# Splitting the second layer's weights on ScalarE and VectorE, two half blocks in each of eight tiles

### What is the reference?

```python
edge_index = jnp.stack([src, dst])
h = jnp.maximum(_layernorm(x, axis=-1), 0.0)
x = x + L0(h)      # support = h @ W0; segment_sum(support[src] * edge_weight, dst)
h = jnp.maximum(_layernorm(x, axis=-1), 0.0)
x = x + L1(h)      # (h @ W1.T + b), summed over edges and self loops with 1/sqrt(deg) norms
```

### What was edited?

ScalarE writes the high part straight from the unscaled block in one scaled pass, and the pass that scaled the block in place is gone. The low part is now made by VectorE (scaled block minus high part, in one instruction) and no longer by GpSimd. Tiles 4 to 11 take two half blocks each instead of four in each of tiles 4 to 7. On VectorE they stand behind the one-hots of the tile and ahead of the other shared work (`support_share`, `chunk_one_hots`, `own_select`, `further`). The load of the rows of tiles 12 to 15 stays in tile 7; the loads of tiles 16 to 19 and the memset ahead of the last one move to tile 11. The stores of the window quads are issued ahead of those of the weights.

```diff
--- before.py
+++ after.py
@@ -316,7 +316,6 @@
         xt_in = [sem(f"xt_in{s}") for s in range(2)]
         x1_out = [sem(f"x1_out{s}") for s in range(2)]
         w1_in = sem("w1_in")
-        wtmp_ready = sem("wtmp_ready")
         whi_ready = sem("whi_ready")
         wlo_ready = sem("wlo_ready")
         w_out = [sem(f"w_out{s}") for s in range(2)]
@@ -404,7 +403,7 @@
         X1_GROUPS = tuple((4 * g, 4) for g in range(4)) + ((16, 3),)
         STEP0 = 4
         W1_FROM = 4
-        W1_AT = {t: tuple(range(4 * (t - W1_FROM), 4 * (t - W1_FROM) + 4)) for t in range(W1_FROM, W1_FROM + 4)}
+        W1_AT = {t: (2 * (t - W1_FROM), 2 * (t - W1_FROM) + 1) for t in range(W1_FROM, W1_FROM + KD)}
         MOMENTS_AT = {4: 4, 8: 5}
         ROW_AT, HOTS_AT, SELECT_AT, TABLE_AT = 5, 6, 9, 16
         OWN_AT = {7: (0, 0), 8: (0, 1), 10: (1, 0), 11: (1, 1), 12: (2, 0), 13: (2, 1), 14: (3, 0), 15: (3, 1)}
@@ -475,15 +474,16 @@
                                        a_rows[q][bass.ds(td * P, P), k0 * P:k1 * P]).then_inc(a_in[e][j], 16)
 
             for w in range(PQ):
+                if w > 0:
+                    store_quad(w - 1, (w - 1) % 2)
                 for g in W1_AT.get(w + STEP0, ()):
                     store_w1(g)
+                if w + STEP0 == W1_FROM + KD // 2 - 1:
+                    load_x(4)
                 if w + STEP0 == max(W1_AT):
-                    load_x(4)
                     load_x(5)
                     sp.wait_ge(pad_done, 1)
                     sp.dma_start(h[0:LAST, T - 1, :], x[(T - 1) * P:N, :]).then_inc(x_in[6], 16)
-                if w > 0:
-                    store_quad(w - 1, (w - 1) % 2)
                 if w + STEP0 == TABLE_AT + 1:
                     sp.wait_ge(own_ready, len(OWN_AT))
                     sp.wait_ge(table_ready, 2)
@@ -719,14 +719,6 @@
             for t in range(STEP0, T):
                 if t + 2 < T:
                     h_left(t + 2)
-                for g in W1_AT.get(t, ()):
-
-                    pool.wait_ge(whi_ready, g + 1)
-                    pool.tensor_tensor(wstage[:, g % 2, 1, :], w_nat[:, g // 2, (g % 2) * H:(g % 2 + 1) * H],
-                                       wstage[:, g % 2, 0, :], ALU.subtract).then_inc(wlo_ready, 1)
-                if t == max(W1_AT):
-                    pool.wait_ge(wlo_ready, 2 * KD)
-                    pool.memset(h[:, T - 1, :], 0.0).then_inc(pad_done, 1)
                 w = t - STEP0
                 if w < PQ:
                     if w + 1 < PQ:
@@ -736,6 +728,9 @@
                         own_step(PRE_STEPS, 0)
                     if w > 0:
                         sum_counts(w - 1, (w - 1) % 2)
+                if t == max(W1_AT):
+                    pool.wait_ge(wlo_ready, 2 * KD)
+                    pool.memset(h[:, T - 1, :], 0.0).then_inc(pad_done, 1)
             with pool.Fori(PQ // 2, QB // 2 - 1) as i:
                 for s in range(2):
                     own_step(i * 2 + s + 1 + PRE_STEPS - PQ, 1 - s)
@@ -1035,6 +1030,13 @@
                                                ALU.mult, ALU.subtract).then_inc(win_evac, 1)
                 dve.wait_ge(win_evac, n + 1)
                 nc.vector.tensor_tensor(a_stage(s)[:, 1], a_stage(s)[:, 1], a_stage(s)[:, 2], ALU.add).then_inc(win_lo, 1)
+
+            def split_left(g):
+
+                dve.wait_ge(whi_ready, g + 1)
+                nc.vector.scalar_tensor_tensor(wstage[:, g % 2, 1, :], w_nat[:, g // 2, (g % 2) * H:(g % 2 + 1) * H],
+                                               scale_of[:, 0:1], wstage[:, g % 2, 0, :],
+                                               ALU.mult, ALU.subtract).then_inc(wlo_ready, 1)
 
             def support_share(w):
                 if w in MOMENTS_AT:
@@ -1149,6 +1151,8 @@
                     hots_of(w, 1, 2)
                 sup_left(w + STEP0 - 1)
                 hots_of(w, 2, 8)
+                for g in W1_AT.get(w + STEP0, ()):
+                    split_left(g)
                 support_share(w)
                 if w + STEP0 == HOTS_AT:
                     chunk_one_hots()
@@ -1357,11 +1361,8 @@
             def split_block(g):
 
                 part = w_nat[:, g // 2, (g % 2) * H:(g % 2 + 1) * H]
-                act.activation(part, part, ACT.Copy, scale=sc[:, 12:13]).then_inc(wtmp_ready, 1)
-
                 need(act, w_out[g % 2], 16 * (g // 2))
-                act.wait_ge(wtmp_ready, g + 1)
-                act.activation(wstage[:, g % 2, 0, :], part, ACT.Copy).then_inc(whi_ready, 1)
+                act.activation(wstage[:, g % 2, 0, :], part, ACT.Copy, scale=sc[:, 12:13]).then_inc(whi_ready, 1)
 
             def std(g):
                 t0, n = X_GROUPS[g]
```

### Where does the old version spend its time?

The page is one execution under the profiler, slowest core; times in us unless marked ns, Lnnn a source line. Parts: engine busy times, 40 slices in busy tenths (PEclk is TensorE's granted clock), DMA queues, the critical chain, the costliest instruction groups (busy, mean ns, idle before and its releaser), DMA issues.

```text
span 1555.2 us, 24669 instructions
## 1 busy us (share of the span) xinstructions
PE 1463.3 (94%) x7584; PEld 772.6 (50%) x7585; DVE 943.6 (61%) x1710; ACT 450.6 (29%) x883; POOL 296.6 (19%) x576
## 2 busy tenths in 40 slices
PE   2887899998999999999999999699999999999999
PEld 2444455554555555445445454245545546546445
DVE  6785776475777866566556552699356355455442
ACT  5655534441222222223223221454003002002000
POOL 3133532341332233222222220000000000000000
PEclk9998989999999999999999999899999999999999
DMA  7201231134667788788778885832403304305102
GB/s 295 109 14 54 81 115 26 23 65 95 141 145 155 158 176 171 164 179 175 173 163 174 175 178 149 332 101 94 146 1 117 122 1 133 106 1 157 30 1 79
DMA packets 414319, 185.63 MB, mean 119 GB/s; under 512 B 379592, under 2 KB 396508, under 8 KB 414184
## 3 DMA queue, kind: packets, MB, share of 16 engines
q1 hardware_dynamic: 329704, 157.82, 39.8%
q10 hardware_dynamic: 84480, 26.22, 6.8%
HBM read 76.45 MB, written 77.11 MB: 99 GB/s over the span
## 4 chain that ended last, share of the span: by engine, by line
PE 83%; DVE 5%; issue 3%; DMA 3%; ACT 3%; DVEq 1%; SPq 1%; POOL 1%; POOLq 0%; ACTq 0%
PE pair L1690 27%; PE pair L1785 21%; PE pair L1841 13%; PE pair L1581 11%; PE pair L1593 7%; DMA wstage<-c_scratch 1%; PE pair L1645 1%; PE pair L1564 1%; DMA slots<-c_scratch 1%; DVE slots L971 1%; DVE slots L974 1%; DVE slots L975 1%; DVE slots L969 0%; SPq L474 0%; DMA a_scratch<-area 0%
## 5 line engine op out<-in xcount | busy, mean ns | idle before, releaser
L1690 PE MATMUL pair<-h,area 128*128 128x512 f16 x2400 | 547.9, 382 | 1.8 <-issue 1.8
L1690 PEld LDWEIGHTS pair<-h,area 128*128 128x128 f16 x2400 | 235.4, 98 | 258.2 <-issue 11.1
L1785 PE MATMUL pair<-area,h 128*128 128x500 f16 x1600 | 340.4, 375 | 6.7 <-DVE h L1228 6.7
L1785 PEld LDWEIGHTS pair<-area,h 128*128 128x128 f16 x1600 | 155.6, 97 | 190.8 <-issue 9.7
L716 POOL TENSOR_TENSOR deg_acc<-deg_acc,area 128x320 f32<-128x320 f32 x160 | 142.3, 889 | 406.5 <-ACT area L1344 406.5
L1841 PE MATMUL pair<-wmat,area 128*125 128x512 f16 x960 | 209.0, 380 | 0.0
L1342 ACT ACTIVATE area<-pair 128x320 f32<-128x320 f32 x160 | 70.0, 438 | 429.8 <-PE pair L1593 424.3
L1593 PE MATMUL pair<-slots 128*128 128x240 f16 x1124 | 150.2, 273 | 41.3 <-DVE slots L975 24.1
L1841 PEld LDWEIGHTS pair<-wmat,area 128*125 128x125 f16 x960 | 131.1, 137 | 75.1
L1593 PEld LDWEIGHTS pair<-slots 128*128 128x128 f16 x1124 | 110.7, 100 | 92.1 <-DVE slots L975 34.8
L1034 DVE SCALAR_TENSOR_TENSOR area<-pair,area 128x320 f16<-128x320 f32 x160 | 78.1, 488 | 122.1 <-ACT area L1344 121.0
(11 more groups left out here) (247 smaller groups left out, 1221.2 us busy)
## 6 DMA issues: line engine op xcount, KB each, us to landing
c_scratch<-area ACTq DMA_DIRECT2D x160, 160.0 KB, 2.9
a_scratch<-area SPq DMA_DIRECT2D x320, 80.0 KB, 2.4
xt<-in_x SPq DMA_DIRECT2D x19, 512.0 KB, 3.9
x_scratch<-xt SPq DMA_DIRECT2D x19, 512.0 KB, 3.6
xt<-x_scratch SPq DMA_DIRECT2D x20, 448.0 KB
out_x<-xt SPq DMA_DIRECT2D x19, 448.0 KB
wstage<-c_scratch SPq DMA_DIRECT2D x17, 500.0 KB, 4.4
slots<-c_scratch SPq DMA_DIRECT2D x17, 500.0 KB, 4.8
```

Of the source, the lines that this page charges most:

```text
L1690: last = pe.matmul(sum_pair(e)[:, half * H:(half + 1) * H], wts(e)[:, q, k, :], hpart(k, r)[:, half * H:(half + 1) * H], start=k == q == r ...
L1785: ins = pe.matmul(sums_of(c, f), hpart(k, q)[:, f * P:(f + 1) * P], counts, start=first and q == 0, stop=last and q == 1, skip_group_check ...
```

### How long did it take before?

| what | value |
|---|---|
| time, median of 3 runs | 1560.62 us (1558.65 to 1561.41) |
| the profiled execution | 1557.0 us, span 1555.2 us |
| PE busy in the span | 1463.3 us, 94% |
| DVE, ACT, POOL busy | 943.6, 450.6, 296.6 us |
| 98 to 215 us (tiles 4 to 8 and the start of 9) | PE 92.56 of 117 us at granted clock 0.88; DVE 82.85, ACT 52.32, POOL 49.30 us |
| 238 to 355 us (tiles 11 to 19) | PE 117.00 of 117 us at clock 1.00; DVE 70.17 us |
| GpSimd's subtraction of a half block (L725) | 16 times, mean 1268 ns in 100 to 420 us |
| ScalarE's passes over a half block (L1360, L1364) | 16 times each, 710 and 630 ns |

### What did the forecast say?

TensorE was taken to bound the whole kernel (94% busy), waiting in tiles 4 to 8 for VectorE. Gains of 11.3 us less losses of 4.9 us left 6.4 us: 1560.6 - 6.4 = 1554.2 us, range 1549 to 1560.5 us.

### What happened to the run time?

New time over old: 0.9957, so close to no change.

The changed kernel took 1552.45 us (median of 5 runs, 1551.45 to 1555.33) against 1560.62 us (1558.65 to 1561.41): 8.2 us less, ratio 0.9957, 95% interval 0.9946 to 0.9967. The forecast was 1554.2 us.

A forecast was written before the change was run, and what follows sets the result against it.

The forecast's parts named there:

- 11.3 us of gain: Tiles 6 and 8: 3.1 and 2.2 us in tile 6, 3.1 us in tile 8, 2.9 us from TensorE keeping its clock.
- 4.9 us of loss: Splits in tile 4, 1.4 us; delayed selection in tile 9, 2.5 us; late load of the last rows, perhaps 1 us.
- matmuls at a lower clock: Tiles 6 and 8: with fewer gaps TensorE keeps its clock and its matmuls run faster, 2.9 us gained for both.
- the 3.75 us gap inside tile 6: TensorE's wait while VectorE's passes ran long beside GpSimd's subtractions; 2.2 of the 3.75 us were to come back.
- the first gap: Tile 8: VectorE's 4.80 us wait for fields goes, but its two splits precede the one-hots; 3.1 us gained.
- a loss of 1.4 us for two splits: Tile 4: VectorE's two splits stand before the further windows, 1.4 us lost.
- The splits' delay of tile 9: Tile 9: the splits delay the selection, which already held the next one-hots back, 2.5 us lost.
- The late load of the last rows: Moments of the last rows wait for a load issued in tile 11, perhaps 1 us lost.

### Why the change made the kernel faster, and where the forecast of its terms failed

The time of a tile is here the distance from TensorE's 16 transposes in it (its mark) to those in the next tile. A kernel "with the bounds" is one in which three register loads are checked at run time against a range; the bounds cost the kernel before 2.2 us (1562.90) and the changed one 7.3 us (1559.78).

**The main cause.** The split of the second weights stood in front of VectorE's one-hots. GpSimd did its subtractions ahead of the fields that the one-hots are built from, so the fields came late; and while GpSimd subtracted, VectorE's own passes ran long. The change ended both in tile 6, and the late fields in tile 8: TensorE's time from mark to mark fell from 23.24 to 14.54 us and from 26.17 to 17.22 us, 17.65 us together. By the traces it gained 20.0 us in tiles 4, 6 and 8 and gave back 16.2 us in tiles 9, 10, 11 and 13; the medians say 8.2 us net, 1560.62 to 1552.45. Before the change, GpSimd's last subtractions ahead of the fields of tile 6, and the passes of VectorE beside its subtractions in tile 6:

```profile
144.97 1.16 POOL L725 TENSOR_TENSOR wstage<-h,wstage 128x512 f16<-128x512 f32 x1 [1.56 <-ACT wstage L1364]
146.31 1.15 POOL L725 TENSOR_TENSOR wstage<-h,wstage 128x512 f16<-128x512 f32 x1 [0.17 <-ACT wstage L1364]
...
154.04 2.39 POOL L670 TENSOR_TENSOR agg_s<-h,agg_s 128x1024 f16<-128x1024 f32 x1
156.38 2.96 POOL L725 TENSOR_TENSOR wstage<-h,wstage 128x512 f16<-128x512 f32 x2
...
154.36 2.62 DVE L971 TENSOR_TENSOR slots<-iota_r,fbuf 128x1024 f16<-128x1024 f16 x1
156.90 1.43 DVE L974 TENSOR_TENSOR slots<-slots,fbuf 128x640 f16<-128x640 f16 x1
158.25 1.43 DVE L975 TENSOR_TENSOR slots<-slots,fbuf 128x640 f16<-128x640 f16 x1
```

**What the forecast had right.** It said that TensorE waits in these tiles for one-hots, that these wait for GpSimd's fields behind the chain of four half blocks, and that passes of VectorE ran long beside GpSimd's subtractions; it gave 1554.2 us, and 1552.45 were measured. With GpSimd's row subtraction (the low parts of a tile of rows, 128x1024) and two weight subtractions (5.3 us) beside them, three passes that take 0.68, 0.48 and 0.48 us took 5.5 us. The Trainium skill's page "SBUF — State Buffer", section "SBUF: two separate sides", says that VectorE and GpSimd share one pair of ports as an exclusive lock: a VectorE instruction with two inputs in SBUF and a GpSimd instruction that reads SBUF exclude each other, and whichever begins first holds the pair for its whole instruction. The trace agrees: a pass that began 0.02 us ahead of GpSimd's row subtraction took 0.48 us, one that began 0.31 us behind it took 2.41 us and ended 0.34 us after the subtraction did.

**Neither part of the change does it alone.** Of the kernels with the bounds (before 1562.90 us, after 1559.78), the spread over eight tiles with the subtractions left on GpSimd ahead of the fields took 1565.62 us, and the move to VectorE and one pass of ScalarE with four half blocks in each of four tiles took 1562.81 us. In tile 6 the spread alone went from 24.12 to 19.49 us, since the fields came in time; with the work off GpSimd as well it was 14.53 us, since the passes of VectorE that TensorE waited for were short again. Four half blocks on VectorE put it behind ScalarE and the stores that free the two slots, and tile 4 rose to 34.29 us.

**The order is enough; the engine need not change.** With the spread, and GpSimd's subtractions moved behind the fields, the kernel took 1556.99 us, 8.6 us less than with the same subtractions ahead of them. That is 2.8 us below the median of the change with the bounds, which is within the noise. So the gain does not need the work to leave GpSimd. Where the subtractions stand ahead of the fields the engine does count: with the same spread, 1565.62 us on GpSimd and 1559.78 on VectorE.

**The gain is not robust.** With the bounds in both kernels the change is worth 3.1 us by the medians and 0.12% by the ratios, and the intervals overlap. Tiles 6 and 8 gained there too (24.12 to 14.53 and 26.82 to 21.18 us), but tiles 9 and 10 took 14.6 us back. In tile 8 of the kernel before, with and without the bounds, and of the changed one with them, a pass of VectorE runs into GpSimd's row subtraction, which the change leaves where it is. Without the bounds the changed kernel missed that meeting by 0.02 us, and 1.7 us of its gain in tile 8 rest on it.

**Terms that were mis-sized.** The forecast summed 11.3 us of gain and 4.9 us of loss; the traces show 20.0 and 16.2. The net came near because both were too small, which is luck and no merit of the sum: 6.4 us were forecast, the traces show 3.8 and the medians 8.2.

- Tiles 6 and 8 were counted at 11.3 us with the clock (3.1 + 2.2 and 3.1 us, and 2.9 us for matmuls at a lower clock) and measured 17.65. All of the 3.75 us gap inside tile 6 went, not 2.2 us of it. In tile 8 the first gap went whole, 3.99 us and not 3.1, and the gap behind the next step went from 2.77 to 1.04 us, which was not counted; with the bounds it was 3.10 us, and the tile 21.18 instead of 17.22 us. The gaps come to 12.6 us; the other 5.0 us, counted at 2.9, are matmuls that ran faster. The granted clock rose from 0.89 to 0.96 in 165 to 210 us.
- Tile 4 was counted as a loss of 1.4 us for two splits ahead of the further windows (a loop for windows whose edges do not fit the fixed steps). That gap did grow, from 4.12 to 5.26 us, but the tile gained 2.37 us in all: without GpSimd's weight subtractions beside them two passes of VectorE took 0.48 and 0.68 us instead of 1.44 and 1.63, the gap behind them fell from 2.73 to 0.86 us, and the 12 matmuls at the end of the tile took 4.03 us instead of 4.88.
- The splits' delay of tile 9 and of the selection in it (VectorE's passes that choose windows from table products of TensorE) was counted at 2.5 us and measured 11.7: 5.89 in tile 9, 5.80 in tile 10. The step that was missed is in tile 8: VectorE works in order, and the splits stand ahead of the moments (the sums for mean and variance) of four tiles of rows. Before, VectorE did these moments in the time in which it waited for the table products; now it waits in front of the split, and the moments come late. VectorE in tile 8, before:

```profile
200.54 4.84 DVE L791 BATCH_NORM_STATS2 stats<-h 128x6 f32<-128x512 f32 x8 [0.50 <-DMA h<-in_x]
...
208.64 0.23 DVE L1101 TENSOR_SCALAR area<-area 128x288 uint16<-128x288 f16 x1 [2.59 <-ACT area L1437]
```

and after:

```profile
189.84 1.41 DVE L1037 SCALAR_TENSOR_TENSOR wstage<-h,sc,wstage 128x512 f16<-128x512 f32 x2 [6.94 <-ACT wstage L1365]
191.18 4.84 DVE L786 BATCH_NORM_STATS2 stats<-h 128x6 f32<-128x512 f32 x8
```

With the moments put ahead of the splits, tile 9 took 13.66 instead of 20.94 us and the kernel 1553.89 instead of 1559.78 us (both with the bounds).

- In tile 10 TensorE waits behind the selection, whose first instruction came 3.2 us after the table products of tile 9 began their copy against 0.7 us before (ScalarE's copy at 207.51 us, VectorE's first selection at 210.69; before 221.04 and 221.78), and behind a pass of VectorE of 2.25 us beside the row subtraction. The first of these was foreseen, at 2.5 us; what the two cost together, 5.80 us, was not.
- The late load of the last rows was counted at 1 us and measured 4.35 in tile 13. VectorE in tile 12, after:

```profile
258.14 4.85 DVE L786 BATCH_NORM_STATS2 stats<-h 128x6 f32<-128x512 f32 x8 [6.66 <-DMA h<-in_x]
```

In the same kernel with the bounds tile 13 lost only 1.28 us: there the moments began 5.6 us ahead of the mark of tile 13, and 4.1 us ahead of it without the bounds.

**What stays open.** The traces place 3.8 us in this stage where the medians differ by 8.2. The execution profiled before was 3.6 us below its median and that profiled after 2.0 us above. Much of what differs from run to run lies behind the stage: from its end to the end of the kernel took 1189.3 us in the trace of before, 1189.9 after, and 1190.3 to 1195.5 in the six kernels with bounds, though the edits leave that part alone but for the bounds; the three of them with 1194.7 us and more are those whose profiled run was 3.3 to 4.2 us above its median. Why it varies is not shown, so the 4.4 us between the two figures are not placed. The bounds cost the changed kernel 7.3 us by the medians, and 5.3 us inside the first stage by the traces (263.45 to 268.79). Two things were not run: four half blocks in each of four tiles with the subtractions behind the fields, which would tell whether the spread is needed at all, and the later row loads and the new order of the stores by themselves.

### What carries over to other kernels?

Ask of every piece of side work what stands behind it in its engine's stream, and what it waits for: here the same subtractions on the same engine cost 8.6 us more ahead of the fields than behind them, and 1.4 us of splits on VectorE cost 5.9 us more with 5 us of moments queued behind their wait than with the moments first. Put side work last in its slot, behind all that is ready earlier. A gain that rests on two engines not meeting within some tenths of a microsecond is fragile: measure it again after any small change beside it.

### What did the runs show of the hardware that was not expected?

- A one-hot pass of VectorE (two f16 operands in SBUF, 128x640) took 0.48 us by itself and 2.41 us when it began 0.31 us after a GpSimd subtraction of 128x1024, with f32 and f16 operands, that took 2.38 us: it ended 0.34 us after that did. An instruction of VectorE with one operand in PSUM and one in SBUF (L879) ran beside the like subtraction in the changed kernel in its usual time, 1.28 us for two.
- Run-time bounds on a register load that is done once in each quad on ScalarE, and in rare loops on the others, cost 2.2 us in one kernel and 7.3 us in the other. The work on the engines is the same. The largest move inside the stage, 4.0 us in tile 8, comes with a pass of VectorE that began behind GpSimd's subtraction instead of ahead of it; the rest is not traced to a cause.
